# Graph attention shifts in pairs on half the partitions, with the maxima spread to rows in a logit bank

**Profiler page.** The page is one execution under the profiler, slowest core; times in us unless marked ns, Lnnn a source line. Parts: engine busy times, 40 slices in busy tenths (PEclk is TensorE's granted clock), DMA queues, the critical chain, the costliest instruction groups (busy, mean ns, idle before and its releaser), DMA issues.

```text
span 472.9 us, 12554 instructions; the slowest of 8 cores (469.9 to 472.9 us)
## 1 busy us (share of the span) xinstructions
PE 436.6 (92%) x5339; PEld 320.8 (68%) x5339; DVE 400.4 (85%) x691; ACT 314.2 (66%) x390; POOL 348.8 (74%) x293
## 2 busy tenths in 40 slices
PE   5998999999999989999988998988986999999995
PEld 2554777677776856776766786757853877787884
DVE  1455889999998989898999899999988899988744
ACT  2326768886755958766958664755677687878680
POOL 1334778899898799889899789888673566655793
PEclk9899999999999999999999999999998999999998
DMA  7897600643001020411310101000010000000013
GB/s 169 170 151 135 91 2 1 117 65 47 1 2 47 1 46 3 92 24 46 44 26 3 46 3 46 1 1 26 23 46 2 0 1 1 2 0 1 1 46 134
DMA packets 17271, 19.67 MB, mean 42 GB/s; under 512 B 1344, under 2 KB 15680, under 8 KB 17216
## 3 DMA queue, kind: packets, MB, share of 16 engines
q0 software_dynamic: 7488, 8.39, 12.1%
q1 hardware_dynamic: 9184, 9.97, 7.5%
q10 hardware_dynamic: 544, 0.52, 0.4%
HBM read 23.07 MB, written 2.10 MB: 53 GB/s over the span
## 4 chain that ended last, share of the span: by engine, by line
PE 56%; DVE 22%; POOL 8%; ACT 7%; issue 5%; DMA 1%; POOLq 0%; SPq 0%; DVEq 0%
PE S L1430 9%; PE R L1461 9%; DVE probs L957 9%; PE S L1382 6%; POOL prest L541 5%; PE S L1579 5%; PE S L1578 5%; PE S L1580 5%; PE R L1382 5%; PE R L1457 3%; ACT probs L709 3%; PE R L1566 3%; PE R L1458 2%; PE R L1459 2%; DVE R L986 2%
## 5 line engine op out<-in xcount | busy, mean ns | idle before, releaser
L541 POOL TENSOR_TENSOR prest<-probs 128x1024 f16<-128x1024 f32 x96 | 182.7, 1917 | 40.3 <-ACT probs L709 40.0
L709 ACT ACTIVATE probs<-probs,lift 128x1024 f32<-128x1024 f32 x128 | 145.5, 1148 | 80.0 <-DVE probs L957 79.7
L957 DVE SCALAR_TENSOR_TENSOR probs<-S,limit 128x1024 f32<-128x1024 f32 x128 | 151.2, 1213 | 2.1 <-PE S L1430 1.9
L1430 PE MATMUL S<-Q,K 64*128 64x512 f16 x768 | 96.4, 378 | 10.0 <-DVE probs L957 8.8
L1457 PE MATMUL R<-V,probs 128*128 128x65 f16 x768 | 100.7, 194 | 3.7 <-DVE osb L984 1.6
L1457 PEld LDWEIGHTS R<-V,probs 128*128 128x128 bf16 x768 | 83.6, 113 | 29.6 <-issue 18.5
L1458 PE MATMUL R<-V,probs 128*128 128x64 f16 x768 | 100.6, 194 | 0.0
L1459 PE MATMUL R<-V,prest 128*128 128x65 f16 x768 | 99.4, 192 | 0.0
L1461 PE MATMUL R<-V,probs 128*128 128x65 f32 x512 | 89.7, 288 | 0.0
L1461 PEld LDWEIGHTS R<-V,probs 128*128 128x128 f32 x512 | 76.7, 190 | 0.0
L1459 PEld LDWEIGHTS R<-V,prest 128*128 128x128 f16 x768 | 72.4, 99 | 0.0
(11 more groups left out here) (207 smaller groups left out, 803.2 us busy)
## 6 DMA issues: line engine op xcount, KB each, us to landing
limit<-adj POOLq DMA_DIRECT2D x12, 512.0 KB, 11.3
xin<-x SPq DMA_DIRECT2D x4, 512.0 KB, 3.9
Q<-x1t SPq DMA_DIRECT2D x4, 512.0 KB, 2.9
probs<-x SPq DMA_DIRECT2D x2, 512.0 KB, 11.9
Q<-adj POOLq DMA_DIRECT2D x4, 256.0 KB, 4.0
out<-xTh SPq DMA_DIRECT2D x2, 512.0 KB, 3.2
xin<-x SPq DMA_DIRECT2D x2, 256.0 KB, 5.9
x1t<-x SPq DMA_DIRECT2D x1, 512.0 KB, 10.3
```

The costliest lines, as they stand in the source:

```text
L541: pool.tensor_tensor(prest[:, t % SLOTS, :, :], probs[:, t % SLOTS, :, :], pbf[:, t % SLOTS, :, :], ALU.subtract).then_inc(pool_rest_made, 1)
L709: act.activation(probs[:, t % SLOTS, :, :], probs[:, t % SLOTS, :, :], ACT.Exp, scale=1.0 / SC, bias=lift[:, 0:1]).then_inc(exped, 1)
L957: dve.scalar_tensor_tensor(probs[:, t % SLOTS, :, :], S[:, t % 2, :, :], -CLIP, limit[:, tile(t), blk(n)].unsqueeze(1).to_broadcast([P, 2, ...
L1430: last = pe.matmul(S[:, t % 2, e, :], lhsT=K[rows_e, kk, o, m * P:(m + 1) * P], rhs=Q[rows_e, n, qk * FT + o, :], start=(kk, qk) == passes ...
```

**Starting point.**

| | before |
|---|---|
| median of 3 runs | 475.23 us (475.15 to 475.89) |
| the profiled execution's own time | 474.67 us |
| its span on the profiled core (all cores) | 472.9 us (469.9 to 472.9) |
| busy in the span: TensorE matmul | 436.6 us, 92% |
| VectorE | 400.4 us, 85% |
| ScalarE | 314.2 us, 66% |
| GpSimd | 348.8 us, 74% |
| chain that ended last: TensorE / VectorE / GpSimd / ScalarE | 56% / 22% / 8% / 7% |

**Computes.**

```python
h = jnp.einsum('bnf,fo->bno', x, W)                  # (8, 2048, 256)
s1 = jnp.einsum('bno,o->bn', h, a[:F, 0])
s2 = jnp.einsum('bno,o->bn', h, a[F:, 0])
e = jax.nn.leaky_relu(s1[:, :, None] + s2[:, None, :], negative_slope=0.2)
e = e + (1.0 - mask) * -1000000000.0
attention = jax.nn.softmax(e, axis=-1)
out = jnp.einsum('bnm,bmo->bno', attention, h)
x = _layernorm(x + out, axis=-1)
```

**Patch.** The two shifts of a step (units 2k and 2k + 1) become two matmuls with 64 rows each: the first on partitions 0 to 63, the second on 64 to 127, both with the constant -1/64 against a row of maxima that stands alike on all partitions (`shift_row`). That row is made from `top`, maximum plus s1 in bf16: four matmuls of 128 columns spread it over the partitions into a logit bank (`spread_tops`), and one ScalarE operation takes its leaky form. The diagonal tiles, their ScalarE and VectorE operations and one of the three small VectorE operations of the row maximum are gone. VectorE takes the row maximum behind both sums of its step, not between them; the transposes come half a step later in TensorE's order. The copies of the first three s1 rows stand ahead of the first exponential, two of them earlier than before; the fourth follows `leaky(0)`. The unit count of the running maximum moves by one in block 0. Renamed semaphores and tiles are left out here.

```diff
         shared = sb("shared", [P, NT, P], F32)
-        mdiag = sb("mdiag", [P, 2, NT, P], BF16)
+        shift_row = sb("shift_row", [P, 2, BLK], BF16)
         bo_hi, bo_lo = (shared[:, 2 * i:2 * i + 2, :].rearrange("p t c -> p (t c)").bitcast(F16)[:, 0:F] for i in range(2))
...
         run = kf[:, 6 * BLK:7 * BLK]
-        onesb = kf[:, 7 * BLK:7 * BLK + P // 2].bitcast(BF16)
+        minus_part = kf[:, 7 * BLK:7 * BLK + P // 2].bitcast(BF16)
...
-        def shifts_due(v):
-
-            return min(UNITS, v + 6 + min(v // 8, 2))
+        def tops_bank(n):
+
+            return D if n == 0 else logit(n * CH * KT)
+
+        def shifts_due(k):
+
+            return min(NB * CH, k + 3 + min(k // CH, 1))
...
-            def make_mdiag(n):
-
-                act.wait_ge(neg_max_made, n + 1)
+            def make_shift_row(n):
+
+                act.wait_ge(tops_spread, n + 1)
                 if n >= 2:
                     act.wait_ge(g_shift, KT * (n - 1) * CH)
-                for t in range(NT):
-                    last = act.activation(mdiag[:, n % 2, t, :], ident[:, :], ACT.Copy, scale=neg_max[:, t:t + 1])
-                last.then_inc(mdiag_made, 1)
+                act.activation(shift_row[:, n % 2, :], tops_bank(n), ACT.Prelu, alpha=SLOPE).then_inc(shift_row_made, 1)
...
                         leaky(2 * k + 3)
-                    if not last and j == MAX_AT:
-                        make_mdiag(n + 1)
                     act.wait_ge(g_added, 2 * k + 2)
                     act.activation(gprobs[k % GP], gprobs[k % GP], ACT.Exp, scale=1.0 / GS, bias=g_lift[:, 0:1]).then_inc(g_exped, 1)
+                    if not last and j == MAX_AT:
+                        make_shift_row(n + 1)
                     if 2 * k + 4 < UNITS:
...
                 read_rows(m)
-            read_s1row(0)
             for h in range(2):
...
                 x1T_value(NB - 1, h)
+            read_s1row(0)
+            read_s1row(1)
             read_columns(3)
...
                 read_rows(m)
-            for u in (1, 2, 0):
-                leaky(u)
-            for n in range(1, NB):
-                read_s1row(n)
+            leaky(1)
+            leaky(2)
+            read_s1row(NB - 2)
+            make_shift_row(0)
+            leaky(0)
+            read_s1row(NB - 1)
             for n in range(NB):
...
                 if n > 0 and m == 0:
-                    dve.wait_ge(max_step, (n - 1) * MAXSTEPS + 1)
+                    if n == 1:
+                        dve.wait_ge(shift_row_made, 1)
+                    else:
+                        dve.wait_ge(max_step, 2 * n)
                 if m == 0:
...
-                G, neg = (msm[:, i, :] for i in range(2))
-                s1 = s12[:, bass.ts(n, NT), 0]
+                G = D[:, 0:NT]
                 dve.wait_ge(run_T, n + 1 + AHEAD)
                 dve.tensor_reduce(G, D.rearrange("p (t c) -> p t c", t=NT), AX.X, ALU.max).then_inc(max_step, 1)
-                dve.wait_ge(max_step, n * MAXSTEPS + 1)
-                dve.scalar_tensor_tensor(neg, G, -1.0, s1, ALU.mult, ALU.subtract).then_inc(max_step, 1)
-                dve.wait_ge(max_step, n * MAXSTEPS + 2)
-                if n > 0:
-                    dve.wait_ge(mdiag_made, n)
-                dve.scalar_tensor_tensor(neg_max[:, :], neg, SLOPE, neg, ALU.mult, ALU.min).then_inc(neg_max_made, 1)
-
-            def make_first_diagonals():
-
-                dve.wait_ge(neg_max_made, 1)
-                for t in range(NT):
-                    last = dve.tensor_scalar(mdiag[:, 0, t, :], identb[:, :], neg_max[:, t:t + 1], None, ALU.mult)
-                last.then_inc(mdiag_made, 1)
+                dve.wait_ge(max_step, 2 * n + 1)
+                dve.tensor_tensor(top[:, :], G, s12[:, bass.ts(n, NT), 0], ALU.add).then_inc(max_step, 1)
...
                     g_add(k, 0)
-                    if n + 1 < NB and j == MAX_AT:
-                        row_max(n + 1)
-                    else:
+                    if j != MAX_AT:
                         for block, m in RUN_AT[k][:1]:
...
                     g_add(k, 1)
+                    if n + 1 < NB and j == MAX_AT:
+                        row_max(n + 1)
                     for block, m in RUN_AT[k][0 if j == MAX_AT else 1:]:
...
             row_max(0)
-            make_first_diagonals()
             for n in range(NB):
...
-            def shift(u):
-
-
-                n, j = divmod(u // KT, CH)
-                if u % (KT * CH) == 0:
-                    pe.wait_ge(mdiag_made, n + 1)
-                pe.wait_ge(g_leaky, max(u + 1, LOGITS))
-                pe.matmul(logit(u), lhsT=onesb, rhs=mdiag[:, n % 2, :, :].rearrange("p t c -> p (t c)"),
-                          start=False, stop=True, skip_group_check=True).then_inc(g_shift, 1)
+            def spread_tops(n):
+
+                pe.wait_ge(max_step, 2 * n + 2)
+                for t in range(NT):
+                    last = pe.matmul(tops_bank(n)[:, t * P:(t + 1) * P], lhsT=top[:, t:t + 1].to_broadcast([P, P]), rhs=identb[:, :],
+                                     start=t == 0, stop=t == NT - 1, skip_group_check=True)
+                last.then_inc(tops_spread, 1)
+
+            def shift(k):
+
+                n, j = divmod(k, CH)
+                if j == 0:
+                    pe.wait_ge(shift_row_made, n + 1)
+                pe.wait_ge(g_leaky, max(KT * (k + 1), LOGITS))
+                for i in range(KT):
+                    part = slice(i * DH, (i + 1) * DH)
+                    pe.matmul(logit(KT * k + i), lhsT=minus_part[part, :], rhs=shift_row[part, n % 2, :],
+                              start=False, stop=True, skip_group_check=True).then_inc(g_shift, 1)
...
                         pe.wait_ge(acc_read, (n - 1) * NT + q + 1 + AHEAD)
+                    if k == 0 and q in (1, 2):
+                        pe.wait_ge(s1row_made, NB - 2 + q)
                     last = gat_part(k, q)
...
                 else:
-                    pe.wait_ge(h_read, 3 * NT + n + 1 + AHEAD)
+                    pe.wait_ge(h_read, (3 * NT, 3 * NT + 2, 3 * NT + 3)[n - 1] + AHEAD)
                 split_mm(s1_bank(n), [(wide[:, 0, ft, :], wide[:, 1, ft, :], xTh[:, ft, blk(n)], xTl[:, ft, blk(n)])
...
                     pe.wait_ge(h_read, m - HB + 1 + AHEAD)
+                if m == 3 * NT + 2:
+                    pe.wait_ge(s1row_made, 2)
                 x1T_ready(m)
...
                 pe.wait_ge(zeros_made, 1)
-                zeros = mdiag[:, 0, :, :].rearrange("p t c -> p (t c)")
+                zeros = shift_row[:, 0, :]
                 for i in range(WARM):
...
             spread(0)
-            pe.wait_ge(h_read, 3 * NT + AHEAD)
-            keep_busy(Sf[:, 0, :], 8)
+            spread(1)
+            keep_busy(Sf[:, 0, :], 4)
             for h in range(2):
...
             gat_columns(4)
-            for m in range(3 * NT + 1, MT):
-                gat_rows(m)
+            gat_rows(MT - 3)
+            gat_rows(MT - 2)
             pe.wait_ge(s12_made, 5)
...
             prime(2)
+            gat_rows(MT - 1)
+            spread(2)
             run_transpose(0)
             prime(0)
-            spread(1)
+            spread(3)
             pe.wait_ge(h_ones, 2)
-            for u in range(LOGITS):
-                shift(u)
-            spread(2)
-            spread(3)
+            spread_tops(0)
+            shift(0)
             pe.wait_ge(h_read, MT + AHEAD)
-            shifted = LOGITS
+            shifted = 1
             for v in range(2 * (NB * CH - 2)):
-                while shifted < shifts_due(v):
-                    n, j = divmod(shifted // KT, CH)
-                    if n < NB - 1 and j == MAX_AT and shifted % KT == 1:
-                        run_transpose(n + 1)
-                    shift(shifted)
-                    shifted += 1
-                if v == 0:
-                    pe.wait_ge(s1row_made, NB)
-                gat_sum(*divmod(v, 2))
-            while shifted < UNITS:
+                k, h = divmod(v, 2)
+                if h == 0:
+                    while shifted < shifts_due(k):
+                        shift(shifted)
+                        shifted += 1
+                        n, j = divmod(shifted, CH)
+                        if 0 < n < NB and j == 0:
+                            spread_tops(n)
+                elif shifted // CH < NB - 1 and shifted % CH == MAX_AT + 1:
+                    run_transpose(shifted // CH + 1)
+                gat_sum(k, h)
+            while shifted < NB * CH:
                 shift(shifted)
...
             gat_last()
```

More of the change, by code:

```diff
@@ L124, in adj_resnorm_kernel @@
         bo_rows = rows[:, 0, 0:F // 2].bitcast(F16)
-        ones16 = mdiag[:, 1, 0, :].bitcast(F16)
+        ones16 = shift_row[:, 1, 0:P].bitcast(F16)
         s12 = sb("s12", [P, MT, 2], F32)
@@ L133, in adj_resnorm_kernel @@
         g_lift = sb("g_lift", [P, 1], F32)
-        msm = sb("msm", [P, 2, NT], F32)
-        neg_max = sb("neg_max", [P, NT], F32)
```

(14 more changed lines are left out.)

**Effect.** Run time stayed within half a per cent, up by 0.20%.

The changed kernel takes 476.2 us (median of 22 runs, lowest 475.31); the kernel before took 475.31 us (median of 22) beside it. The ratio is 1.0020, with a 95% interval of 1.0013 to 1.0028: slower by about 1 us, where 4.2 us less was forecast. Medians are of all executions, ratios of the fast ones alone, without those in which the cores of a die ran at a lower clock throughout (3 of the changed kernel's 22, at 508 to 528 us).

A forecast was written before the change was run, and what follows sets the result against it. TensorE was taken to set the pace in the graph layer, with VectorE a close second in the second block. The terms, 5.8 - 0.9 + 1.4 - 1.5 - 0.6 = 4.2 us less, gave 471.0 us, range 467.5 to 474.4.

The forecast's parts named there:

- The overlap of the pairs: Graph layer: 64 shift matmuls, 13.8 us in all, become 32 overlapping pairs of 0.25 us, 8.0 us; 5.8 us less.
- the unlikely other side: Pairs don't overlap, each switch costs 0.1 us, TensorE waits 2 us per maximum: about 484 us; chance of slower 0.09.
- VectorE and the sending order: First two graph-layer blocks: VectorE, nearly full, gives back little of its own; 0.6 us of the gain lost there.
- The wait for the maximum: TensorE waits in its own order for VectorE's row maximum: 0.5 us for each of three blocks, 1.5 us lost.
- Spreading the maxima: Four added 128-column matmuls a block on TensorE, about 0.22 us each time: 0.9 us lost.
- The start: Start of the graph layer: with s1 row copies mostly moved ahead, the first exponential comes 1.4 us earlier.

**Why the prediction was wrong.**

The forecast was 471.0 us; it came to 476.2 us, 1 us more than before. (A step is 256 neighbours of a block of 512 output nodes; steps are counted through from 0, eight to a block.) The main cause is in two parts. First, the saving the sum was built on does not exist: a step of the graph layer takes TensorE 3.08 us with the two shifts on half the rows each and 3.09 us with two full-row shifts. Second, the new order of sending made a stop of TensorE at the start of block 1: the step before it grew from 3.31 to 5.95 us, and five of eight cores ran on at half the clock behind it, which cost them another 1.6 us. With the late sending alone put into the kernel before, that took 477.4 us against 474.96 (ratio 1.0065, 1.0044 to 1.0086).

Point by point:

1. **The overlap of the pairs, counted as 5.8 us: measured 0.01 us a step, 0.3 us in all.** This is the step that failed most. It was worked out from the score matmuls, 0.25 us a pair, but these are sent in runs of six pairs (12 matmuls cover 1.47 us), where the switch between half and full rows is paid once. The pairs do overlap, as the prediction had it, but the overlap is paid for. A shift pair stands alone between full-row sums. It starts 0.20 us after the last of them, not 0.11, and holds off the next for 0.32 us, not 0.215. With both shifts on the same half, so that they can't overlap, a step took 3.30 us and the kernel 481.2 us: overlap saves 0.22 us a step. With both on full rows a step took 3.09 us and the kernel 476.3 us: the two switches, 0.09 and 0.11 us, cost what the overlap saves. The Trainium skill's page "TensorEngine Tiling (Array Packing)", section Key Properties, says that a change of tiling mode drains TensorE. By that rule such a gap is to be expected at each change, and this trace agrees, with about 0.1 us each way. The prediction named the switch at 0.1 us a pair, but only as the unlikely other side in which the pairs do not overlap, and did not price it in the sum.

2. **VectorE and the sending order, counted as 0.6 us: measured 2.64 us in one step, and the half clock.** Before, the lead of the shifts over the sums grew by one unit at step 4 and one at step 8; the change lets it grow by a whole step at step 8. The shifts of step 10 so went out at the head of step 8, half a step to a whole step later than before. VectorE frees block 0's accumulators only behind its masking of step 10, and TensorE needs them for step 8's sums. On the changed kernel's core at half clock:

```profile
core 4: us, PE busy (x) PEld busy (x) DVE busy (x) ACT busy (x) POOL busy (x), PEclk, DMA share, GB/s
384.00:390.00 6.00, 6.00 (x53) 4.67 (x52) 5.53 (x9) 4.83 (x7) 3.79 (x2) 1.00 0.00 0
390.30:393.30 3.00, 0.61 (x4) 0.11 (x3) 2.67 (x8) 2.33 (x4) 1.89 (x1) 1.00 0.00 0
393.50:397.50 4.00, 4.00 (x24) 2.82 (x22) 3.50 (x8) 2.67 (x5) 1.89 (x1) 0.59 0.01 4
398.00:402.00 4.00, 4.00 (x36) 3.14 (x35) 3.74 (x6) 2.51 (x4) 2.06 (x2) 1.00 0.00 0
```

   TensorE is full, then busy 0.61 of 3.00 us, then fully busy with a granted clock of 0.59 and 24 matmuls where 36 fit in the same time later: most of it is at the lower level, 1.2 GHz. Sending the shifts of step 10 half a step or a step earlier brought the kernel to 473.8 us, 0.43% under the changed one, and no core of the two profiles fell to the half clock behind the stop. It did not end the stop (5.38 us for the step, or 5.05 for the one before it): two pairs in one go on three logit banks leave about 1.96 us apart, since the second needs a bank that VectorE empties and ScalarE fills only after the first. No run has the pairs without such a wait. The prediction let 0.6 us be lost at VectorE because it is nearly full; it never followed the sending order, and so not which step's shifts the read of the accumulators stands behind.

3. **The wait for the maximum, counted as 1.5 us of loss: none.** The prediction let TensorE wait 0.5 us in each of three blocks. In the changed kernel the addition behind the maximum ended about 0.3 us before the pair ahead of the spread was sent, and the four small matmuls of the spread followed at once:

```profile
379.43 0.70 DVE L1162 TENSOR_REDUCE R<-R 128x4 f32<-128x512 f32 x1
380.17 0.16 DVE L1164 TENSOR_TENSOR top<-R,s 128x4 bf16<-128x4 f32 x1
...
380.65 0.39 PE L1570 MATMUL R<-shift_row,K 64*128 64x512 bf16 x2
380.98 0.40 PE L1558 MATMUL R<-identb,top 128*128 128x128 bf16 x4
...
383.96 0.39 PE L1570 MATMUL R<-shift_row,K 64*128 64x512 bf16 x2
```

   What the prediction did not see lay in the kernel before: TensorE waited there around each block's maxima. It sent the first shift of block 1 ahead of step 5's sums and waited 0.98 us for it, while ScalarE made four diagonal tiles, an exponential and then the unit's logits. The chain that ended last in the kernel before shows it:

```profile
379.59 0.62 ACT mdiag L808 x2
380.21 0.27 issue
380.48 0.39 ACT mdiag L808
380.87 1.04 ACT K L826
381.91 0.59 ACT R L800
382.50 0.14 issue
382.63 0.38 PE R L1566
```

   Steps 3, 4, 9 to 12 and 17 to 20 together took 35.5 us before and 32.8 us after, 2.7 us less (0.2 us of it only a shift sent elsewhere). Most of this came with the pairs' order of sending, and not with the diagonal tiles that are gone: the changed kernel sends the first shift of block 1 a step later, ahead of step 6's sums (383.96 above), and does not wait for it. With single shifts in the old order and the new way of the maxima, 35.2 us (3.75 + 3.98 + 3.38 + 3.65 + 3.31 + 3.47 + 3.28 + 3.65 + 3.31 + 3.47) were left, and the wait ahead of that shift was still 0.50 us:

```profile
382.37 0.38 PE L1568 MATMUL R<-shift_row,K 128*128 128x512 bf16 x1 [0.50 <-ACT R L804]
```

   So the order of sending that made the stop of point 2 also brought this gain, which the forecast had not counted: that the result is only 1 us above the kernel before, and not more, is luck.

4. **Spreading the maxima, counted as 0.9 us: about right.** It adds 0.23 us in each of three blocks (a step with it takes 3.75 us: 3.08 us of a plain step, 0.44 us of transposes, and the rest), 0.7 us; the fourth is sent ahead of the first step.

5. **The start, counted as 1.4 us: measured 0.7 us, and little of that lasts.** From the last transposes of the second layer's input to the first sum it is 15.9 us on every core after and 16.6 us on every core before. The first exponential comes 1.1 us earlier counted from the transposes of the maximum, but these come 0.4 us later, since ScalarE makes two of the row copies, 0.60 and 0.62 us, ahead of the reads that feed the last running maxima. The first step's sums then take 0.5 us more (4.82 against 4.28 us), so the second step begins 20.7 us behind those transposes where it was 20.8. The sums wait for nothing there: they run for most of that step at the lower clock (granted 0.62 over it, 0.71 before; medians of the cores). The changed kernel, core 4:

```profile
348.38 0.60 ACT L816 ACTIVATE K<-R 128x512 f32<-128x512 f32 x1
348.86 0.62 ACT L816 ACTIVATE K<-S 128x512 f32<-128x512 f32 x1
...
356.55 0.60 ACT L811 ACTIVATE shift_row<-R 128x512 bf16<-128x512 f32 x1 [1.16 <-PE R L1558]
357.05 0.69 ACT L804 ACTIVATE R<-K,s 128x512 f32<-128x512 f32 x1
...
360.26 1.15 ACT L826 ACTIVATE probs<-probs,g_lift 128x1024 f32<-128x1024 f32 x1 [0.56 <-DVE probs L1245]
```

On a core that fell to the half clock this adds up to 2.64 + 1.6 - 2.7 - 0.7 us and 0.5 us more for the first step, 1.3 us; the trace has 1.4 us from those transposes to the last sum (119.3 to 120.7 us). On the three others it is nothing (119.3 to 119.7 us). The slowest core sets the time.

The rest of the change without its pairs, with single full-row shifts in the old order, took 474.4 us against 474.96: a ratio of 0.9991 whose interval reaches 1.0002. In its profile it takes 118.9 us from those transposes to the last sum, where it was 119.3; that the whole gains is likely but not shown.

**What to carry to other kernels.**

A pair on half the rows is worth its overlap only in a run: price one switch into and one out of the half-row form, here 0.2 us together, which is what one 512-column matmul costs, so a lone pair gains next to nothing. When an engine's sends are regrouped, follow for each buffer hand-over which send the releasing engine stands behind in its own order; sends moved back by half a step to a whole step here made a stop of 2.6 us. The same order can gain elsewhere, as the first shift of a block did here: look at each hand-over by itself. And count the time after a stop as well: on the cores that it hit, the clock behind it cost more than half of the stop again.

**What the runs showed of the hardware.**

- A lone pair of 64-row matmuls of 512 columns between 128-row ones: 0.20 us to start after the last one (0.11 without a switch) and 0.32 us from there to the next (0.215 without). The starts of the two lie within 0.01 us.
- The stop, a step 2.9 us longer than a plain one, was followed by the lower clock on five of eight cores in the profile of the changed kernel, six of eight with full-row pairs (2.75 us longer), five of eight with both shifts on the same half (2.65) and one of eight with the late sending in the kernel before (2.75); with the stop cut to 2.0 and 2.3 us, on none of sixteen. Before each the engine had been full. The length of the stop alone does not decide it: behind stops of the same length six cores fell in one kernel and one in another. On the lower clock the sums went out 0.21 us apart instead of 0.11. The Trainium skill's "TensorE: Matmul & The Clock Gate", section "What's actually happening", describes two levels, granted by how busy the engine has been of late; the granted clock of 0.59 behind the stop and 1.00 before it fits that. Why equal cores differ was not tried.
- With full-row pairs four cores took 8.3 us and four 6.6 us from the second layer's last input transposes to those of the maximum, where the change sends four filler matmuls, not eight. So did one core each with the shifts of step 10 sent half a step and a step earlier, and none in the changed kernel's own profile. On such a core the granted clock fell in that stretch (0.72 below; 1.00 on a core that took 6.6 us). That the fillers are the cause was not tried.

```profile
core 1: us, PE busy (x) PEld busy (x) DVE busy (x) ACT busy (x) POOL busy (x), PEclk, DMA share, GB/s
344.00:350.00 6.00, 4.77 (x42) 2.90 (x41) 5.30 (x10) 4.42 (x9) 5.06 (x9) 1.00 0.22 89
350.00:356.00 6.00, 6.00 (x42) 3.91 (x43) 3.46 (x5) 3.54 (x11) 2.55 (x4) 0.72 0.01 1
```
